# Loads alone on one DMA queue, stores on another, low halves of ctx on VectorE alone, keys of two heads copied from SBUF

## The chip, the cores and the metric

The kernel runs as one program on all eight cores of one Trainium2 chip (two dies of four cores). The time is the device time in microseconds of the slowest core. Engines are called PE (TensorE), DVE (VectorE), ACT (ScalarE), POOL (GpSimd) and SP (SyncE, which here only issues DMAs).

## What is computed

x has 4 x 256 rows of 256 features; each core has 128 of them. The context has 4 x 1601 = 6404 rows, shared by all. The reference, cut to what matters:

```python
q = (layernorm(x) @ Wq + bq) / 4                       # 16 heads of 16
k, v = ctx @ Wkv + bkv
q, k = fq_sym(q, axis=-1), fq_sym(k, axis=-1)          # int8 grid per row and head
v = fq_sym(v, axis=keys)                               # int8 grid per column
attn = fq_unsigned(softmax(q @ k.T))                   # 8-bit grid per row
x = x + tanh(g_xattn) * ((attn @ v) @ Wp + bp)
x = x + tanh(g_ffn) * moe(layernorm(x))                # router softmax, top 8 of 64 experts, plus a shared one
```

## The kernel before, in words

Every core computes the keys and values of all 6404 context rows, then attention for its own 128 rows, then all 64 experts in 16 groups of four. The program is written out by hand, engine by engine, and every engine runs its list in order; semaphores tie them together.

**Key and value stage.** The context is cut in 13 chunks of 512 columns (`NC`, `KC`; the last has 260). For each chunk c: SP loads it into `ctxc[:, c % 2]` (`load`, L321 to L325); ACT rounds it to its high half (`split_high`, L514 to L518); the low half `ctx_lo` is ctxc less ctx_hi, for the first 128 features (512 elements a partition) by DVE (L942 to L945), for the other 128 by POOL (L418 to L421). PE multiplies in three products per pair (`product`, L84 to L86): `project_k` writes `pk`, `project_v` writes `pv`. DVE then quantises the keys (`quantise`, L977 to L995): `amax` (a maximum of 128x1024 from PSUM), `kscale` (a small 128x64 tensor_scalar in SBUF), `kinv` (reciprocal), `kint` (from PSUM), `kq`. POOL splits kq in three bf16 parts (`split_keys`: `kr` L430, `klo` L433), PE turns them (`turn_keys`, L709), ACT copies them from PSUM to `turned` (`take_turned`, L533), and SP stores them to DRAM (`store`, L327 to L330, tensor kT_parts). ACT copies the values to `vT` (`take_v`, L523), DVE takes their maxima `vm` (L1000). DVE's order in loop step c is: quantise(c), a step of the queries' own work for some c, v_maxima(c - 1), split_low(c + 2). PE's is: project_k(c), project_v(c - 1), turn_keys(c - 1). `pk` is one buffer, so project_k(c + 1) waits until kint(c) has read it.

**Order on SP's queue.** One list carries everything: load(c), then store(c - 4), for c from 2 on, and store waits for `turned_taken`. At c = 8 SP waits for `q_taken`, issues three stores of the queries and five small loads, at c = 9 it loads `qT`.

**Attention stage.** `scores` (L776) multiplies qT by kT. Both have 48 rows that matter (16 per part); the tiles have 128 partitions, the other 80 set to zero by POOL memsets (L438, L452). DVE copies each piece of scores from PSUM to `s` with its maximum (L1044; seven pieces a head), ACT takes the exponential to 8 bits (L585), PE turns it (L797), ACT copies (L593), POOL unpacks to bf16 `pT` (L486), PE weighs the values (L814). Each head's keys come from kT_parts by a DMA (`load_head`, L332 to L337). The first ten chunks' keys of heads 0 and 1 are loaded when store(9) has landed; the last three chunks of head 0 come from `turned` by small DMAs (L387); the rest of head 1 waits for all stores (L392 to L395). Between, ACT and POOL round the values (`vint`, L572 and L456), PE turns them (`turn_values`, L759, handed out over the score pieces by VTURNS), ACT keeps them (L578), and POOL unpacks them to `v` (L473) once all stores have landed, because v lies where turned lay. Ahead of that POOL folds the gate into bp and scales Wp (L459 to L463).

**Feed-forward stage** from about 262 us on; only its inputs' place in the lists is touched.

## Time and profile before

| | us |
|---|---|
| Median of 3 runs (lowest, highest) | 329.58 (329.54, 331.03) |
| The profiled execution | 328.02 |
| Its span, slowest core (all cores 316.4 to 325.9) | 325.9 |
| Granted clock of TensorE, mean of that core | 0.947 of 2.4 GHz |

How to read it: the span runs from the first to the last instruction of the slowest core; 2.1 us of the profiled execution's own time lie around it. All times of rows are in microseconds from the span's start, and all rows are of core 0. A group or a timeline row gives in brackets, or behind the bar, the idle time of the engine before it and what ended it.

### The profile page before, as it was taken

How to read it: one execution, taken by the hardware profiler on the slowest of the kernel's cores; microseconds unless marked ns; L12 is line 12 of the kernel's file. 1: busy time of each engine (PE TensorE's matmuls, PEld its weight loads, DVE VectorE, ACT ScalarE, POOL GpSimd, SP SyncE). 2: the span in 40 equal slices, each digit the busy share in tenths (PEclk: the TensorE clock that was granted, in tenths of full speed). 3: DMA queues.
4: the chain of work that ended last, by engine and by line, in shares of the span. 5: the costliest groups of instructions: out<-in, count | busy, mean ns of one | idle time of the engine just before them, and what ended most of it. 6: DMA issues, size and time to landing. Idle time of an engine off the chain costs nothing.

```text
span 325.9 us, 6041 instructions; the slowest of 8 cores (316.4 to 325.9 us)
## 1 busy us (share of the span) xinstructions
PE 263.4 (81%) x2374; PEld 204.8 (63%) x2394; DVE 268.4 (82%) x457; ACT 212.1 (65%) x228; POOL 207.1 (64%) x149
## 2 busy tenths in 40 slices
PE   0659997899949999655788888888888768999996
PEld 0548786788848887332355555555555557878885
DVE  0787996999477998965999999999999996686641
ACT  2423434614153445992999999999999967676632
POOL 0428874775646666949788888778888881362321
PEclk9989999979978999995999999999999975999999
DMA  7740099963997249377488887745551019940000
GB/s 147 199 129 2 9 157 208 200 170 65 174 186 201 97 112 186 105 138 105 82 181 184 181 203 210 172 78 95 86 100 27 0 31 306 403 142 19 0 2 17
DMA packets 22044, 41.63 MB, mean 128 GB/s; under 512 B 3584, under 2 KB 16080, under 8 KB 21248
## 3 DMA queue, kind: packets, MB, share of 16 engines
q1 hardware_dynamic: 22016, 41.25, 56.7%
q8 instruction: 19, 0.31, 0.4%
q14 instruction: 9, 0.07, 0.1%
HBM read 30.95 MB, written 10.16 MB: 126 GB/s over the span
## 4 chain that ended last, share of the span: by engine, by line
DVE 43%; PE 31%; DMA 14%; ACT 6%; issue 3%; SPq 3%; POOL 0%; DVEq 0%; ACTq 0%; POOLq 0%
DVE s L1044 29%; DMA ctxc<-in_ctxT 9%; PE pacc L919 4%; PE pk L84 3%; PE pk L85 2%; PE pk L86 2%; DMA kT_parts<-turned 2%; DMA kT<-kT_parts 2%; PE pgu L86 2%; PE pgu L84 2%; PE pgu L85 2%; PE pv L86 2%; PE pv L84 2%; PE pv L85 2%; ACT e L585 2%
## 5 line engine op out<-in xcount | busy, mean ns | idle before, releaser
L1044 DVE TENSOR_SCALAR_CACHE_REDUCE s<-ps 128x1024 f32<-128x1024 f32 (+2 forms) x112 | 117.9, 1106 | 6.2 <-PE ps L776 6.2
L486 POOL TENSOR_SCALAR pT<-words 128x2048 bf16<-128x2048 uint8 (+1 forms) x56 | 86.8, 1575 | 20.5 <-ACT words L593 20.5
L585 ACT ACTIVATE e<-s,bias,sq 128x6404 uint8<-128x6404 f32 x15 | 85.9, 5725 | 8.2 <-DVE bias L1035 8.2
L776 PE MATMUL ps<-kT,qT 128*128 128x512 bf16 (+1 forms) x188 | 57.9, 382 | 26.4 <-DVE s L1044 11.9
L776 PEld LDWEIGHTS ps<-kT,qT 128*128 128x128 bf16 x208 | 13.4, 98 | 46.6 <-DVE s L1044 27.9
L523 ACT ACTIVATE vT<-pv,bv 128x512 f32<-128x512 f32 (+1 forms) x25 | 15.7, 675 | 41.4 <-PE pv L86 41.4
L430 POOL TENSOR_TENSOR kr<-kq 128x1024 f32<-128x1024 f32 (+1 forms) x13 | 24.3, 1869 | 27.7 <-DVE kq L994 27.6
L84 PE MATMUL pk<-wkv_hi,ctx_hi 128*128 128x256 f32 x94 | 32.8, 349 | 6.3 <-DVE kint L987 6.3
L814 PEld LDWEIGHTS po<-v,pT 128*128 128x128 bf16 (+1 forms) x832 | 27.5, 97 | 10.7 <-DVE pT L1066 2.7
L797 PE MATMUL pw<-ident,e 128*128 128x128 f32 x192 | 30.2, 282 | 3.0 <-ACT e L610 1.7
L797 PEld LDWEIGHTS pw<-ident,e 128*128 128x128 f32 x192 | 24.5, 145 | 12.8 <-ACT e L610 2.3
L420 POOL TENSOR_TENSOR ctx_lo<-ctxc,ctx_hi 128x512 fp32r<-128x512 f32 (+1 forms) x13 | 19.5, 1501 | 17.7 <-ACT ctx_hi L518 17.7
L814 PE MATMUL po<-v,pT 128*128 128x16 bf16 (+1 forms) x832 | 27.8, 171 | 3.0 <-DVE pT L1066 2.5
L518 ACT CAST ctx_hi<-ctxc 128x1024 fp32r<-128x1024 f32 (+1 forms) x13 | 13.1, 1011 | 24.0 <-DMA ctxc<-in_ctxT 24.0
L508 POOL TENSOR_TENSOR act_in<-gu,share 128x256 f32<-128x256 f32 (+1 forms) x17 | 12.0, 712 | 26.0 <-DVE gu L1138 25.9
L85 PE MATMUL pk<-wkv_lo,ctx_hi 128*128 128x256 f32 x94 | 28.5, 304 | 0.0
L86 PE MATMUL pk<-wkv_hi,ctx_lo 128*128 128x256 f32 x94 | 28.4, 302 | 0.0
L433 POOL TENSOR_TENSOR klo<-kr 128x1024 bf16<-128x1024 f32 (+1 forms) x13 | 26.5, 2041 | 1.0
L84 PEld LDWEIGHTS pk<-wkv_hi,ctx_hi 128*128 128x128 f32 x94 | 20.4, 217 | 7.4 <-issue 7.3
L944 DVE TENSOR_TENSOR ctx_lo<-ctxc,ctx_hi 128x512 fp32r<-128x512 f32 (+1 forms) x13 | 13.5, 1039 | 13.7 <-ACT ctx_hi L518 13.7
L1094 DVE TENSOR_TENSOR w_lo<-w,w_hi 128x1024 fp32r<-128x1024 f32 x14 | 17.2, 1233 | 7.8 <-ACT w_hi L633 7.8
L84 PE MATMUL pv<-ctx_hi,wkv_hi 128*128 128x512 f32 (+1 forms) x50 | 20.7, 414 | 0.1
(183 smaller groups left out, 631.3 us busy)
## 6 DMA issues: line engine op xcount, KB each, us to landing
w<-in_experts SPq DMA_DIRECT2D x16, 768.0 KB, 7.9
kT_parts<-turned SPq DMA_DIRECT2D x12, 768.0 KB, 7.6
kT<-kT_parts SPq DMA_DIRECT2D x14, 600.4 KB, 6.4
ctxc<-in_ctxT SPq DMA_DIRECT2D x12, 512.0 KB, 9.2
kT<-kT_parts SPq DMA_DIRECT2D x2, 480.0 KB, 7.0
wkv<-in_Wkv SPq DMA_DIRECT2D x2, 256.0 KB, 7.0
kT_parts<-turned SPq DMA_DIRECT2D x1, 390.0 KB, 7.4
ctxc<-in_ctxT SPq DMA_DIRECT2D x1, 260.0 KB, 4.0
```

The costliest lines, as they stand in the source:

```text
L84: nc.tensor.matmul(out, a_hi, b_hi, start=start, stop=False)
L85: nc.tensor.matmul(out, a_hi, b_lo, start=False, stop=False)
L86: return nc.tensor.matmul(out, a_lo, b_hi, start=False, stop=stop)
L420: pool.tensor_tensor(ctx_lo[:, c % CTXS, 1, 0:width(c)], ctxc[:, c % 2, 1, 0:width(c)], ctx_hi[:, c % CTXS, 1, 0:width(c)].bitcast(F32), A ...
L430: pool.tensor_tensor(flat(kr1[:, b])[:, 0:n], flat(kq[:, b])[:, 0:n], split_view(kq, b)[:, 0:n], ALU.subtract).then_inc(rest_ready, 1)
L433: pool.tensor_tensor(klo[b][:, :, :].rearrange("p i d -> p (i d)")[:, 0:n], flat(kr1[:, b])[:, 0:n], split_view(kr1, b)[:, 0:n], ALU.subtr ...
L486: nc.gpsimd.tensor_scalar(*unpacking(u % 2, g), 1.0, 0.0, ALU.mult, ALU.add).then_inc(unpacked, 1)
L585: nc.scalar.activation(e8[:, u % 2, :], s[:, u % 2, :], ACT.Exp, bias=bias[:, u % 2:u % 2 + 1], scale=sq[:, u:u + 1], accum_out=sums[:, u: ...
L776: mm = nc.tensor.matmul(ps[:, piece_buffer(u, c), b - a:b - a + m], qT[:, u, :], kT[:, u % 2, b:b + m], start=True, stop=True)
L797: mm = nc.tensor.transpose(out[0:m, (t % 4) * P:(t % 4 + 1) * P], ew[:, t * P:t * P + m], ident[:, :])
L814: mm = nc.tensor.matmul(po[:, u * HD:(u + 1) * HD], pT[0:m, u % 2, t, :], v[0:m, u, t, :], start=(t == 16 * order[0]), stop=(t == min(16 * ...
L1044: nc.vector.tensor_scalar(s[:, j, a:a + w], ps[:, piece_buffer(u, c), 0:w], 1.0, None, ALU.mult, ALU.max, accum_out=smax[:, j, c:c + 1]).t ...
```

## The change

What it does, in the order of the program:

- **Layout on the host.** The context is laid out chunk by chunk so that each partition reads one run of 4 KB (before: two of 2 KB), and each half of Wkv one run of 2 KB.
- **Loads.** ctxc has three buffers in place of two (`RAW`). SP's queue holds loads and the small `near` copies only; load(c + 1) still stands behind near(c - 4), which waits for turned_taken. The first chunk comes in two halves, with semaphores of their own (first_in, hi_first, lo_first), and the bias bk on 3 partitions in place of 128.
- **Stores** and the three stores of the queries are issued by ACT, right behind the copy that they follow.
- **Near copies.** Heads 0 and 1 take all their keys from `turned` in SBUF, two DMAs per chunk; nothing of them is read from DRAM. take_turned(c) now also waits for the near copies of chunk c - 2.
- **48 rows.** qT and kT have 48 partitions; the memsets go. bk3 has 3 partitions, and ones is read on 3.
- **ctx_lo** is made by DVE alone, one instruction of 1024 elements a partition; POOL's half goes.
- **Small DVE operations.** qmax, the maxima `amax_near` of chunks 5, 6 and 8 to 11, vcol, and the scaled queries lie in free columns of the PSUM tile pq; sq is worked out from qmax.
- **Order on DVE.** bk3's five operations come ahead of the first ctx_lo; the statistics of x move from ahead of quantise(0) to behind it, h to behind quantise(1), and each of the queries' steps one chunk later; ctx_lo of chunk 2 moves behind quantise(0).
- **PE.** 18 matmuls that nothing reads run ahead of the first product (`warm`).
- **POOL.** The folding of bp and the scaling of Wp move to behind heads 8 and 9 (`SPARE`).
- **VTURNS** turns one tile of values behind each piece of scores from the third on, where before four pieces had none, three one and five two.

The diff, cut to its core:

```diff
+RAW = 3
+NEAR = 2
...
+SPARE = 8
...
+        qmax, amax_near, vcol = pq[:, 0:H], pq[:, 3 * H:7 * H], pq[:, KC - KD:KC]
         pk_first = stages[3]["pk_first"]
...
-        VTURNS = [0] * 4 + [1] * 3 + [2] * 5
+        VTURNS = [0] * 2 + [1] * NC
...
         def _(sp):
...
             def load(c):
-                if c >= 2:
-                    sp.wait_ge(lo0_ready, c - 1)
-                    sp.wait_ge(lo1_ready, c - 1)
-                sp.dma_start(ctxc[:, c % 2, :, 0:width(c)],
-                             ctx_view[:, :, c * KC:c * KC + width(c)]).then_inc(ctx_in[c % 2], 16)
...
-            def store(c):
+                if c >= RAW:
+                    sp.wait_ge(lo_ready, c - RAW + 1)
+                w = width(c)
+                sp.dma_start(ctxc[c % RAW][:, :, 0:w],
+                             io["ctx"][c * D * KC:c * D * KC + D * w].rearrange("(p k n) -> p k n", p=P, k=KD)
+                             ).then_inc(ctx_in[c % RAW], 16)
...
+            def near(c):
...
-                sp.dma_start(kT_d[:, :, :, c * KC:c * KC + width(c)].rearrange("g p t n -> p t g n"),
-                             turned[:, c % 2, :, :, 0:width(c)]).then_inc(stored[c % 2], 16)
...
-            def load_head(u, a=0, b=NK):
+                w = width(c)
+                for u in range(NEAR):
+                    sp.dma_start(kT[:, u, c * KC:c * KC + w],
+                                 turned[u * HD:(u + 1) * HD, c % 2, :, 0, 0:w]).then_inc(near_in[c % 2], 16)
...
+            def load_head(u):
...
-                sp.dma_start(kT[0:QR, u % 2, a:b],
-                             kT_d[g, r:r + HD, :, a:b].rearrange("d t n -> (d t) n")).then_inc(heads_in[u % 2], 16)
+                sp.dma_start(kT[:, u % 2, :],
+                             kT_d[g, r:r + HD, :, :].rearrange("d t n -> (d t) n")).then_inc(heads_in[u % 2], 16)
...
-            load(0)
...
+            first = io["ctx"][0:D * KC].rearrange("(p k n) -> p k n", p=P, k=KD)
+            sp.dma_start(ctxc[0][:, :, 0:D], first[:, :, 0:D]).then_inc(first_in, 16)
...
+            sp.dma_start(ctxc[0][:, :, D:KC], first[:, :, D:KC]).then_inc(ctx_in[0], 16)
...
+            load(2)
...
-            for c in range(2, NC):
+            for c in range(RAW, NC):
...
                 if c >= 4:
-                    store(c - 4)
+                    near(c - 4)
...
-                    sp.wait_ge(q_taken, 1)
...
-                        sp.dma_start(qT_d[:, :, part, :].rearrange("g p n -> p g n"),
...
-                if c == 9:
+                if c == 11:
...
-                    sp.dma_start(qT[0:QR, :, :], qT_d.rearrange("g (h d) t n -> (d t) (g h) n", d=HD)).then_inc(q_loaded, 16)
-            store(NC - 4)
...
-                load_head(u, 0, HEADW)
...
-                sp.wait_ge(turned_taken, c + 1)
...
-                    sp.dma_start(kT[part:QR:PARTS, 0, c * KC:c * KC + width(c)],
...
-                    store(c)
...
-                store(c)
...
-            load_head(1, HEADW)
...
+                    sp.dma_start(qT[:, :, :], qT_d.rearrange("g (h d) t n -> (d t) (g h) n", d=HD)).then_inc(q_loaded, 16)
+            for c in range(NC - 4, NC):
+                near(c)
+            for b in range(2):
+                sp.wait_ge(stored[b], 16 * len(range(b, NC, 2)))
+            for u in range(2, 5):
...
-            load_head(4)
...
         def _(pool):
...
-            def split_low(c):
-                pool.wait_ge(hi_ready, c + 1)
-                pool.tensor_tensor(ctx_lo[:, c % CTXS, 1, 0:width(c)], ctxc[:, c % 2, 1, 0:width(c)],
-                                   ctx_hi[:, c % CTXS, 1, 0:width(c)].bitcast(F32), ALU.subtract).then_inc(lo1_ready, 1)
...
             def split_keys(c):
...
-            split_low(0)
-            split_low(1)
...
-            split_low(2)
             for c in range(NC):
...
-                if c == 1:
...
                 split_keys(c)
-                if 2 <= c < NC - 2:
-                    split_low(c + 2)
-                if 3 <= c < 3 + ZEROS:
-                    at = slice((c - 3) * NK // ZEROS, (c - 2) * NK // ZEROS)
...
+                pool.wait_ge(near_in[b], 16 * NEAR * len(range(b, NC, 2)))
...
+            def fold_gate():
...
+            def scale_wp():
...
+                if u == SPARE:
+                    fold_gate()
+                if u == SPARE + 1:
+                    scale_wp()
...
         def _(act):
             def split_high(c):
-                act.wait_ge(ctx_in[c % 2], 16 * (c // 2 + 1))
+                act.wait_ge(ctx_in[c % RAW], 16 * (c // RAW + 1))
                 if c >= CTXS:
...
-                nc.scalar.copy(ctx_hi[:, c % CTXS, :, 0:width(c)], ctxc[:, c % 2, :, 0:width(c)]).then_inc(hi_ready, 1)
+                at = slice(0 if c else D, width(c))
+                nc.scalar.copy(ctx_hi[:, c % CTXS, :, at], ctxc[c % RAW][:, :, at]).then_inc(hi_ready, 1)
...
                 if c >= 2:
...
-                if c == NC - 1:
...
+                    act.wait_ge(near_in[c % 2], 16 * NEAR * (c // 2))
...
+            def store(c):
+                act.wait_ge(turned_taken, c + 1)
+                act.dma_start(kT_d[:, :, :, c * KC:c * KC + width(c)].rearrange("g p t n -> p t g n"),
+                              turned[:, c % 2, :, :, 0:width(c)]).then_inc(stored[c % 2], 16)
...
+            act.wait_ge(first_in, 16)
+            nc.scalar.copy(ctx_hi[:, 0, :, 0:D], ctxc[0][:, :, 0:D]).then_inc(hi_first, 1)
             split_high(0)
             split_high(1)
...
+            split_high(2)
...
-            split_high(2)
...
             for c in range(NC):
...
                     take_turned(1)
+                    store(1)
                 take_v(c)
+                if c == 1:
...
                     split_high(c + CTXS)
-                if c == 5:
+                if c == 6:
...
+                    act.wait_ge(q_taken, 1)
...
+                        act.dma_start(qT_d[:, :, part, :].rearrange("g p n -> p g n"),
...
                     take_turned(c if c > 1 else 0)
+                    store(c if c > 1 else 0)
             take_turned(NC - 2)
+            store(NC - 2)
...
                     take_turned(NC - 1)
+                    store(NC - 1)
...
         def _(pe):
...
-                pe.wait_ge(lo0_ready, c + 1)
-                pe.wait_ge(lo1_ready, c + 1)
+                if c == 0:
+                    pe.wait_ge(lo_first, 1)
+                else:
+                    pe.wait_ge(lo_ready, c + 1)
                 if c >= 2:
...
+                    if c == 0 and i == 2:
+                        pe.wait_ge(lo_ready, 1)
...
+            def warm(n):
+                for _ in range(n):
+                    nc.tensor.matmul(pv[:, 1, :].rearrange("p (a n) -> p a n", n=P), ones[:, :],
...
+            warm(12)
             pe.wait_ge(w_lo, 1)
+            warm(4)
+            pe.wait_ge(hi_first, 1)
+            warm(2)
...
             for c in range(1, NC + 1):
...
-                if c == 1:
...
+                if c == 3:
                     pe.wait_ge(hT_ready, 1)
...
+                if c == 1:
...
                 project_v(c - 1)
-                if c == 6:
+                if c == 7:
...
                 for c in range(NSC):
-                    if c == 0:
-                        pe.wait_ge(heads_in[u % 2], 16 * (u // 2 + 1 + (u % 2 if u > 1 else 0)))
...
-                        pe.wait_ge(heads_in[1], 32)
+                    if c == 0 and u >= NEAR:
+                        pe.wait_ge(heads_in[u % 2], 16 * (u // 2))
                     if u == 0:
-                        for i in range(TAILS):
...
+                        for n in range(-(-SCS[c][0] // KC), -(-sum(SCS[c]) // KC)):
+                            pe.wait_ge(near_in[n % 2], 16 * NEAR * (n // 2 + 1))
                     scores(u, c)
...
             def split_low(c):
                 dve.wait_ge(hi_ready, c + 1)
-                nc.vector.tensor_tensor(ctx_lo[:, c % CTXS, 0, 0:width(c)], ctxc[:, c % 2, 0, 0:width(c)],
-                                        ctx_hi[:, c % CTXS, 0, 0:width(c)].bitcast(F32), ALU.subtract).then_inc(lo0_ready, 1)
+                at = slice(0 if c else D, width(c))
+                nc.vector.tensor_tensor(ctx_lo[:, c % CTXS, :, at], ctxc[c % RAW][:, :, at],
+                                        ctx_hi[:, c % CTXS, :, at].bitcast(F32), ALU.subtract).then_inc(lo_ready, 1)
...
             weights_low(0)
+            q = Steps(dve, qsteps)
...
+            q.then(nc.vector.tensor_tensor(bkr, bk, hi, ALU.subtract))
...
+            dve.wait_ge(hi_first, 1)
+            nc.vector.tensor_tensor(ctx_lo[:, 0, :, 0:D], ctxc[0][:, :, 0:D], ctx_hi[:, 0, :, 0:D].bitcast(F32),
+                                    ALU.subtract).then_inc(lo_first, 1)
             split_low(0)
-            q = Steps(dve, qsteps)
...
-            q.then(nc.vector.tensor_tensor(bkr[:, :], bk[:, :], hi, ALU.subtract))
...
-            dve.wait_ge(x_in, 16)
-            q.then(nc.vector.bn_stats(stats[:, :], x[:, :]))
-            q.then(nc.vector.bn_aggr(mv[:, :], stats[:, :]))
-            q.then(nc.vector.tensor_scalar(ln[:, 0:1], mv[:, 1:2], LN_EPS, None, ALU.add))
-            assert q.n == VAR1
-            rsqrt_steps(nc, q, root, dve, mv, ln, 1)
...
-            split_low(2)
...
+            def normalise_x():
+                dve.wait_ge(x_in, 16)
+                q.then(nc.vector.bn_stats(stats[:, :], x[:, :]))
+                q.then(nc.vector.bn_aggr(mv[:, :], stats[:, :]))
+                q.then(nc.vector.tensor_scalar(ln[:, 0:1], mv[:, 1:2], LN_EPS, None, ALU.add))
+                assert q.n == VAR1
...
+            def finish_h():
+                rsqrt_steps(nc, q, root, dve, mv, ln, 1)
...
+                peak = amax_near if 5 <= c < NC - 1 and c != 7 else amax
+                if c == 8:
+                    dve.wait_ge(q_taken, 1)
...
-                kst.then(nc.vector.tensor_reduce(amax[:, 0:n * H], ph, AX.X, ALU.max, apply_absolute_value=True))
-                kst.then(nc.vector.tensor_scalar(scale[:, 0:n * H], amax[:, 0:n * H], 1.0 / 127.0, QMIN, ALU.mult, ALU.max))
+                kst.then(nc.vector.tensor_reduce(peak[:, 0:n * H], ph, AX.X, ALU.max, apply_absolute_value=True))
+                kst.then(nc.vector.tensor_scalar(scale[:, 0:n * H], peak[:, 0:n * H], 1.0 / 127.0, QMIN, ALU.mult, ALU.max))
...
                 quantise(c)
...
-                if c == 3:
+                qs = pq[:, D:2 * D]
+                if c == 0:
+                    normalise_x()
+                    split_low(2)
+                if c == 1:
+                    finish_h()
+                if c == 4:
                     dve.wait_ge(q_ready, 1)
...
-                    q.then(nc.vector.tensor_reduce(qmax[:, :], qh, AX.X, ALU.max, apply_absolute_value=True))
-                if c == 4:
-                    q.then(nc.vector.tensor_scalar(qscale[:, :], qmax[:, :], 1.0 / 127.0, 4 * QMIN, ALU.mult, ALU.max))
...
+                    q.then(nc.vector.tensor_reduce(qmax, qh, AX.X, ALU.max, apply_absolute_value=True))
+                if c == 5:
+                    q.then(nc.vector.tensor_scalar(qscale[:, :], qmax, 1.0 / 127.0, 4 * QMIN, ALU.mult, ALU.max))
...
-                    q.then(nc.vector.tensor_scalar(sq[:, :], qscale[:, :], 0.25, None, ALU.mult))
-                if c == 5:
-                    q.then(nc.vector.tensor_tensor(qh, qh, last_axis(qinv[:, :], HD), ALU.mult))
-                    nc.vector.tensor_scalar(qint[:, :], qf[:, :], ROUND, ROUND, ALU.add, ALU.subtract).then_inc(qint_ready, 1)
+                    q.then(nc.vector.tensor_scalar(sq[:, :], qmax, 0.25 / 127.0, QMIN, ALU.mult, ALU.max))
+                if c == 6:
+                    q.then(nc.vector.tensor_tensor(qs.rearrange("p (h e) -> p h e", e=HD), qh, last_axis(qinv[:, :], HD),
+                                                   ALU.mult))
+                    nc.vector.tensor_scalar(qint[:, :], qs, ROUND, ROUND, ALU.add, ALU.subtract).then_inc(qint_ready, 1)
                 if c >= 1:
                     v_maxima(c - 1)
...
-            vs.then(nc.vector.tensor_reduce(vcol[:, :], vm[:, :, :], AX.X, ALU.max))
-            vs.then(nc.vector.tensor_scalar(sv[:, :], vcol[:, :], 1.0 / 127.0, QMIN, ALU.mult, ALU.max))
+            vs.then(nc.vector.tensor_reduce(vcol, vm[:, :, :], AX.X, ALU.max))
+            vs.then(nc.vector.tensor_scalar(sv[:, :], vcol, 1.0 / 127.0, QMIN, ALU.mult, ALU.max))
...
+    ctx = g["ctx_2048"].reshape(NK, D)
...
+        "ctx": np.concatenate([ctx[a:a + KC].T.reshape(KD, P, -1).transpose(1, 0, 2).reshape(-1) for a in range(0, NK, KC)]),
```

## Rows read from the trace of the kernel before

**Rows 1.** The page, part 4: shares of the chain that ended last, by engine.

```profile
DVE 43%; PE 31%; DMA 14%; ACT 6%; issue 3%; SPq 3%; POOL 0%; DVEq 0%; ACTq 0%; POOLq 0%
```

**Rows 2.** Windows: start:end, length, busy per engine (instructions), granted clock, DMA share, GB/s.

```profile
16.79:20.19 3.40, 0.00 (x0) 0.00 (x0) 2.85 (x10) 1.14 (x2) 1.54 (x2) 1.00 0.56 154
20.79:32.84 12.05, 12.05 (x74) 10.78 (x73) 9.56 (x13) 3.62 (x5) 7.45 (x4) 0.86 0.16 45
32.84:123.46 90.62, 81.41 (x660) 71.35 (x659) 77.02 (x87) 37.42 (x43) 60.51 (x38) 0.94 0.72 145
40.00:50.00 10.00, 10.00 (x100) 9.00 (x98) 8.11 (x10) 2.71 (x3) 7.86 (x5) 1.00 1.08 164
101.46:109.19 7.73, 7.73 (x65) 6.73 (x64) 7.57 (x9) 3.55 (x4) 4.41 (x4) 1.00 0.36 93
137.00:139.30 2.30, 2.08 (x14) 1.55 (x15) 2.27 (x8) 2.30 (x3) 2.15 (x5) 1.00 1.12 331
151.00:154.20 3.20, 3.15 (x10) 1.84 (x11) 2.19 (x5) 1.06 (x1) 3.20 (x4) 0.50 0.52 72
197.80:205.38 7.58, 6.16 (x77) 4.10 (x79) 7.54 (x18) 7.41 (x7) 6.20 (x5) 1.00 0.76 187
```

**Rows 3.** Groups by line and shape, DVE, 32.8 to 123.4 us.

```profile
L982 DVE TENSOR_REDUCE amax<-pk 128x64 f32<-128x1024 f32 x10 | 12.2, 1221 | 2.6 <-PE pk L684 2.6
L944 DVE TENSOR_TENSOR ctx_lo<-ctxc,ctx_hi 128x512 fp32r<-128x512 f32 x8 | 9.6, 1195 | 8.7 <-ACT ctx_hi L518 8.7
L983 DVE TENSOR_SCALAR kscale<-amax 128x64 f32<-128x64 f32 x10 | 8.0, 801 | 0.3
...
L1018 DVE TENSOR_SCALAR qint<-qf 128x256 bf16<-128x256 f32 x1 | 1.9, 1866 | 0.0
L1015 DVE TENSOR_SCALAR sq<-qscale 128x16 f32<-128x16 f32 x1 | 1.6, 1596 | 0.0
...
L1011 DVE TENSOR_REDUCE qmax<-qf 128x16 f32<-128x256 f32 x1 | 0.4, 421 | 0.0
```

**Rows 4.** Tile ctx_lo, DVE: ns min/median/max over all thirteen.

```profile
L944 DVE TENSOR_TENSOR ctx_lo<-ctxc,ctx_hi x13: 681/1152/1418, 8.7 to 115.2; 128x512 fp32r<-128x512 f32 x12, 128x260 fp32r<-128x260 f32 x1
```

**Rows 5.** Timeline of DVE: start, duration, instruction, [idle before it <- releaser].

```profile
39.88 1.41 DVE L944 TENSOR_TENSOR ctx_lo<-ctxc,ctx_hi 128x512 fp32r<-128x512 f32 x1
...
118.00 0.20 DVE L983 TENSOR_SCALAR kscale<-amax 128x64 f32<-128x64 f32 x1
...
123.46 0.96 DVE L982 TENSOR_REDUCE amax<-pk 128x48 f32<-128x768 f32 x1 [0.96 <-PE pk L684]
...
129.89 0.99 DVE L1029 TENSOR_SCALAR sv<-vcol 128x2 f32<-128x2 f32 x1
```

**Rows 6.** Timeline of POOL, the same columns.

```profile
38.86 1.89 POOL L430 TENSOR_TENSOR kr<-kq 128x1024 f32<-128x1024 f32 x1 [1.26 <-DVE kq L994]
40.83 2.22 POOL L433 TENSOR_TENSOR klo<-kr 128x1024 bf16<-128x1024 f32 x1
...
143.81 13.15 POOL L473 TENSOR_SCALAR v<-vwords 128x1024 bf16<-128x1024 int8 x13 [4.58 <-DMA kT_parts<-turned]
```

**Rows 7.** The chain of waits in order of time: start, duration, what.

```profile
39.97 10.28 DMA ctxc<-in_ctxT
...
80.28 9.75 DMA ctxc<-in_ctxT
...
136.34 7.38 DMA kT_parts<-turned
...
144.17 6.84 DMA kT<-kT_parts
```

**Rows 8.** Timeline of DVE from 146 us.

```profile
146.88 1.23 DVE L1044 TENSOR_SCALAR_CACHE_REDUCE s<-ps 128x1024 f32<-128x1024 f32 x1 [2.83 <-PE ps L776]
...
152.01 0.96 DVE L1044 TENSOR_SCALAR_CACHE_REDUCE s<-ps 128x772 f32<-128x772 f32 x1 [3.09 <-PE ps L776]
```

**Rows 9.** Timeline of PE: its first matmul.

```profile
10.68 0.55 PE L84 MATMUL pk_first<-wkv_hi,ctx_hi 128*128 128x256 f32 x1 [10.68 <-POOL ctx_lo L420]
```

130 lines of the change are left out of this document (54 added, 76 removed).

## The prediction

> **What bounds the kernel now.** I read the page first: of the chain that ended last DVE carries 43%, PE 31%, and DMA transfers 14% [rows 1]. DVE then is the engine to follow, and a DMA on the chain means that somebody is sometimes kept waiting. A mean over the span hides three stages, so I cut it into windows [rows 2]. From 32.84 to 123.46 us, ten chunks of keys and values, DVE works 77.0 of 90.6 us. In one head of attention (197.80 to 205.38) it works 7.54 of 7.58 us. The feed-forward stage is led by PE, and nothing in it changes. So the change can pay in two places: where DVE idles in the first stage, and between the stages.
>
> In the first stage DVE's groups show the idle time [rows 3]: 8.7 us ahead of ctx_lo, ended by ACT's ctx_hi, which itself waited for a load, and 2.6 us ahead of amax, 0.2 of it before 32.84. The amax at 123.46 adds 0.96 [rows 5]. With rounding that is 12.0 us in all. The chain names the loads: one issued at 39.97 landed after 10.3 us, one at 80.28 after 9.8 [rows 7]. The second stood behind SP's wait for q_taken and eight small issues; the first right behind a store of 768 KB on the same queue. Between the stages DVE has two gaps of 2.83 and 3.09 us [rows 8], both ended by scores whose keys came by DMA: the last stores land 7.38 us after 136.34, and the keys of head 2 land 6.84 us after 144.17 [rows 7].
>
> **How DVE and POOL meet.** Most of the sum hangs on this, so read the two timelines side by side [rows 5, 6]. At 38.86 POOL starts kr, which runs to 40.75. DVE's ctx_lo is reported from 39.88 and ends at 41.29, 0.54 us after kr, and POOL's klo, started at 40.83, takes 2.22 instead of kr's 1.89 for as many elements. A ctx_lo of 512 columns took between 0.68 and 1.42 [rows 4]. So the one that comes second stands still until the other's instruction is over. The same shows in kscale: 0.20 us at 118.00 [rows 5], 0.80 on average [rows 3]. amax, which reads PSUM, shows no such stretch: ten of them average 1.22, and the 123.46 one, of 768 columns, took 0.96. The Trainium skill (SBUF — State Buffer, the reading of its diagram) says that a VectorE operation with two SBUF inputs, or in a two-port mode, and GpSimd share a port pair under an exclusive lock. By that the rows are no accident of this trace, and work moved from POOL to DVE can still be stopped by POOL.
>
> **The change, part by part.** All sums are against the profiled execution, 328.0 us (span 325.9).
>
> (A) *Start, up to amax of chunk 2 at 32.84.* The first product runs at 10.68, after POOL's half of ctx_lo [rows 9]. Afterwards half a chunk is enough, but five bk3 operations stand ahead of it (0.42 each, like qmax of the same 256 columns [rows 3]) and wait for ident, behind the same 768 KB of loads. I give the first product no gain; but nothing waits for bk3 inside it and the clock is up, so I estimate amax(0) at 16.5 instead of 20.79. Then DVE does what lay before: the statistics and h (2.85 us of work from 16.79 to 20.19 [rows 2]), ctx_lo of chunk 2 (1.2) and 0.6 more of ctx_lo of chunk 3, now beside POOL's key parts, for which I add 1.5 of waits. With the 9.56 us that DVE works between 20.79 and 32.84 [rows 2] that is 15.7: amax of chunk 2 at 32.2. A gain of 0.6; I take **1**. Bounds: -1 (one more wait of kr's length) and +4 (the whole early start is kept). The 18 warming matmuls run while PE has nothing to read.
>
> (B) *Chunks 2 to 11.* The work is 90.6 - 12.0 = 78.6 us. **ctx_lo:** kr ends 1.97 us after kq does, the two vm take 1.2 (kr starts at 38.86, ctx_lo at 39.88), so DVE waits 0.8 and then works 1.1 for 1024 columns: 1.9. Eight of these and a short one of 1.4 are 16.8, against 9.6 [rows 3] and about 1.15 [rows 4]: **+6.0**. Lower bound 1.2 each, no wait: 0. Upper bound 3.9, behind klo as well: +24. I take the middle because in the rows the start falls inside kr with 0.8 us to spare. In steps 4 and 6 the queries' two operations (0.42 each) use up that spare, and ctx_lo slips behind klo: I add **+1.5** for both. **kscale:** for chunks 5, 6 and 8 to 11 it reads PSUM, a case that this trace lacks; the bounds are 0.20 and 0.80, and I take 0.2, as amax doesn't stretch: six times 0.6, **-3.6**. **sq** goes from 1.60 to 0.2 and **qint** from 1.87 to 0.45, by the same reasoning: **-2.8**. Work: 79.7 us, 8.0 a chunk. So what ctx_lo costs on DVE is about paid by the PSUM operands, and the gain is the idle time.
>
> How much idle is left? PE needs 7.73 us for a chunk when it never stops [rows 2], just under DVE, so the two will brush, and the short last chunk will keep DVE waiting as before (0.96). The loads: SP's queue no longer carries stores or the wait for q_taken, but load(c + 1) stands behind near(c - 4), hence behind turned_taken, as it stood behind store. It is needed almost two chunks later, some 13 us, against the 10.3 that a late one took; nearly all should be in time. I put 2.2 us of idle. B takes 81.9 instead of 90.6: **8.7**. ACT gets 16 DMA issues; it is busy 3.55 of 7.73 us [rows 2], so they hide, unless an issue blocks: then split_high and take_v queue behind it, and PE waits for them. POOL loses the memsets and its ctx_lo; it idled anyway.
>
> (C) *From chunk 12 to the first score copy.* sv takes 0.99 beside klo [rows 5], 0.2 from PSUM: **+0.8**. Against it, turn_values(0) now stands behind the third score piece and waits for chunk 12's turned copy, which ACT makes only after store(11)'s issue and a first rounding of vT; DVE will miss about **0.7**. Net 0.1.
>
> (D) *Between the stages.* Call T the start of the score copies, 131.0 before (sv ends at 130.88 [rows 5], a short reciprocal follows). Heads 0 and 1 need no DRAM, so DVE runs through to T + 15.0. Head 2 needs all stores. Store(11) is issued at about T + 1 and store(12) at T + 4; before, both were issued by T + 5.3 and landed 7.38 later, at T + 12.7 [rows 7]. Taking the last at T + 8.7 (the smaller store alone at the same rate, behind the end of the larger), 6.84 for the load of head 2 and 0.9 to the first copy, head 2 starts at T + 16.5: a stall of 1.5 instead of 5.9 [rows 8] and a short one behind it. Gain **4.6**, bounds 3 and 6. POOL's unpacking of the values (13.15 us from 143.81 [rows 6]) starts 4 us earlier against T, and head 3, whose weighing needs it, 4.6 earlier: it stays hidden.
>
> (E) *The rest.* A head stays at 7.58 us. Folding bp and scaling Wp are 2.15 us of POOL [rows 2], which has 1.38 free in each of heads 8 and 9: hidden. The score matmuls have as many columns as before: nothing.
>
> Sum: 1 + 8.7 + 0.1 + 4.6 = 14.4. 328.0 - 14.4 = 313.6 for the profiled execution; the median of the runs shown lies 1.6 above it, so **315.2**. Chance **0.60**.
>
> **Rivals.** (1) *The DMA engines bind the first stage* (0.17). Between 40 and 50 us their share is 1.08 at 164 GB/s [rows 2]. A chunk moves 512 + 768 + 96 KB, 1.41 MB, 8.6 us at that rate, against DVE's 8.0: 6 us over ten chunks, less 1 counted as load waits, so **320**. Against it: at 101.46 the share is 0.36. The Trainium skill (DMA: Bandwidth & Descriptors, Issuing engines are not separate DMA queues) says that transfers of two issuers run on the same 16 engines and interleave; by that the second queue adds no bandwidth, and this rival's time is what comes of it.
>
> (2) *DVE and POOL lock each other out longer* (0.12): ctx_lo comes late, behind klo, in most chunks, 1.1 net each over eight, and the start is at its lower bound: 315.2 + 9 + 2, **326**. For it: PE and DVE are within 0.3 us a chunk, so any wait shifts the order.
>
> (3) *Better than counted* (0.07): no idle left, start at +4, no stall for head 2: 315.2 - 2.2 - 3 - 1.5 = **308.5**.
>
> (4) *Slower: the clock falls in the attention stage* (0.04). Place: heads 2 to 15, with 48 rows of the array in use. In 151.00 to 154.20, after DVE and PE had waited for keys, the granted clock was 0.50, the lower level of 1.2 GHz [rows 2, 8]. One head takes PE 6.16 us at 1.00, so 12.3 at 0.50 against DVE's 7.58: 4.7 for each of 14 heads, 66 us, **381**. It decides from a mean clock under 0.81, and ends slower than before from about 0.71. Against it: the 80 rows dropped held only zeros, and the turning and weighing matmuls are unchanged.
>
> **Numbers.** The range 307 to 323 takes in the forecast with its bounds (A -1 to 4, idle 0 to 6, D 3 to 6), rival 1 and rival 3; outside are rival 4 and most of rival 2. Faster by over 0.5%: all but rival 4 and a tail of rival 2, 0.93; within 0.5% (about what a measurement of this kernel can tell from no change) 0.03; slower 0.04.
>
> **What would show it.** Right: amax of chunk 2 near 32; ten chunks in 82 us with under 3 us of DVE idle; ctx_lo near 1.9, kscale of the six chunks at 0.2; head 2's first copy 16.5 us after head 0's; 7.58 us a head. Wrong: ctx_hi waiting for loads for over 4 us in all (rival 1), ctx_lo near 3 us (rival 2), a clock under 0.9 from 160 to 250 us (rival 4).

## The result, and the profile after

The kernel after takes **380.13 us** (median of 4 runs, 379.71 to 381.31) against 330.3 for the kernel before on the same chip: a ratio of 1.154, interval 1.150 to 1.158. The forecast was 315.2 us with a range of 307 to 323. It is slower by 50 us where 15 less were expected, and rival 4 of the prediction, the clock in the attention stage, is what happened. Some executions, of any of these kernels, run slower with the cores of one die at a lower granted clock; from here on all medians and ratios leave those out, and a ratio compares with the kernel before on the same chip.

The clock that the throttle granted in 40 slices of the span (tenths), from the page of the kernel before:

```profile
PEclk9989999979978999995999999999999975999999
```

And four lines of the page of the kernel after: the same clock, the shares of the chain that ended last, and the groups of the copies that wait for the score matmuls and of the score matmuls themselves.

```profile
PEclk9589999999999975555555555555555556699999
...
PE 76%; DVE 9%; DMA 7%; ACT 3%; SPq 2%; issue 2%; ACTq 0%; POOL 0%; DVEq 0%; POOLq 0%
...
L1069 DVE TENSOR_SCALAR_CACHE_REDUCE s<-ps 128x1024 f32<-128x1024 f32 (+2 forms) x112 | 122.8, 1109 | 51.7 <-PE ps L786 51.7
...
L786 PE MATMUL ps<-kT,qT 48*128 48x512 bf16 (+1 forms) x208 | 100.8, 592 | 4.2 <-DMA kT<-turned 3.5
```

The chain has turned over: PE carries 76% where it had 31% and DVE 43% [rows 1], and DVE's copies wait 51.7 us for scores. Where the clock went shows in windows of the kernel after (the columns of rows 2).

```profile
120.00:137.00 17.00, 14.53 (x125) 11.01 (x123) 12.50 (x23) 10.91 (x14) 11.78 (x7) 1.00 0.49 96
137.00:138.00 1.00, 1.00 (x5) 0.23 (x4) 1.00 (x1) 1.00 (x2) 0.82 (x1) 0.71 1.17 156
138.00:142.00 4.00, 0.57 (x2) 0.17 (x2) 1.26 (x4) 3.58 (x3) 0.00 (x0) 0.50 1.09 123
...
200.00:250.00 50.00, 50.00 (x330) 22.40 (x329) 35.49 (x72) 35.04 (x28) 30.35 (x20) 0.50 0.58 125
250.00:310.00 60.00, 60.00 (x436) 27.06 (x435) 42.98 (x85) 39.55 (x32) 33.47 (x25) 0.50 0.23 42
...
330.00:378.00 48.00, 44.81 (x253) 36.85 (x250) 26.59 (x53) 27.32 (x54) 14.91 (x19) 1.00 0.29 94
```

The clock is full up to 137 us, falls to 0.50 at the start of attention, and stays there until the last scores are done at 310, with PE busy for all of 50 and all of 60 us. The kernel before also fell to 0.50 there once, in 151.00 to 154.20 [rows 2], but was at 1.00 again by 156. A head now takes longer: on DVE's timeline, from the maximum of head 1 to that of head 15, 14 heads apart,

```profile
155.46 0.16 DVE L1074 TENSOR_REDUCE nmax<-smax 128x1 f32<-128x7 f32 x1
...
310.78 0.16 DVE L1074 TENSOR_REDUCE nmax<-smax 128x1 f32<-128x7 f32 x1
```

155.32 us pass, 11.1 a head, against 7.58 [rows 2].

The first stage brought nothing either, taken as a whole. DVE's groups there, 36.4 to 124.9 us, to be held against rows 3:

```profile
L952 DVE TENSOR_TENSOR ctx_lo<-ctxc,ctx_hi 128x1024 fp32r<-128x1024 f32 x9 | 14.8, 1645 | 4.5 <-ACT ctx_hi L498 4.5
...
L1000 DVE TENSOR_REDUCE amax<-pk 128x64 f32<-128x1024 f32 x4 | 4.9, 1223 | 2.6 <-PE pk L682 2.6
...
L1001 DVE TENSOR_SCALAR kscale<-pq 128x64 f32<-128x64 f32 x6 | 1.3, 225 | 0.2
...
L1043 DVE TENSOR_SCALAR qint<-pq 128x256 bf16<-128x256 f32 x1 | 0.4, 425 | 0.0
L1039 DVE TENSOR_SCALAR sq<-pq 128x16 f32<-128x16 f32 x1 | 0.2, 174 | 0.0
```

The small operations on PSUM came out as forecast (0.22, 0.43 and 0.17 us), ctx_lo a little better (1.65 for 1.9). But the time is gone elsewhere: the amax of chunk 2 starts at 36.42 and not at 32.2, the ten chunks behind it take 88.4 us and not 81.9 (before: 90.6), and sv starts at 131.48, where before it started at 129.89 [rows 5]. PE's timeline around one bias matmul tells one reason:

```profile
54.66 0.27 PE L85 MATMUL pk<-wkv_lo,ctx_hi 128*128 128x256 f32 x1
54.77 0.28 PE L86 MATMUL pk<-wkv_hi,ctx_lo 128*128 128x256 f32 x1
54.98 0.28 PE L682 MATMUL pk<-bk,ones 3*128 3x256 bf16 x1
55.19 0.50 PE L84 MATMUL pv<-ctx_hi,wkv_hi 128*128 128x512 f32 x1
```

On 128 rows, a matmul of 256 columns starts 0.11 to 0.12 us after the one before it. Into the 3-row one and out of it the steps are 0.21 us each. There are four in a chunk. The chain shows another, a load of ctx that was issued late and landed late:

```profile
70.47 0.58 SPq L335
...
71.09 0.59 SPq L335
...
71.72 0.89 SPq L377
...
72.65 1.51 SPq L377
...
75.66 13.75 DMA ctxc<-in_ctx
```

L335 is near, L377 the five loads for later stages; the load behind them lands at 89.4, after 13.75 us. And from 128 us on, the same view shows the start of attention waiting for the near copies of chunk 11's keys:

```profile
132.41 0.58 SPq L335
...
133.03 8.96 DMA kT<-turned
...
142.08 1.01 PE ps L786 x2
```

### The profile page after: what moved, and what is told of

The parts are those of the page before. It is cut to its first block, busy times and chain, and to the rows that moved or that the text cites. A ratio compares the mean times of both kernels' runs of the same rounds, so it can differ in the third digit from the quotient of the medians.

```text
span 378.3 us, 6079 instructions; the slowest of 8 cores (374.4 to 378.3 us)
## 1 busy us (share of the span) xinstructions
PE 354.0 (94%) x2412; PEld 219.0 (58%) x2412; DVE 272.3 (72%) x458; ACT 214.5 (57%) x229; POOL 184.9 (49%) x129
## 4 chain that ended last, share of the span: by engine, by line
PE 76%; DVE 9%; DMA 7%; ACT 3%; SPq 2%; issue 2%; ACTq 0%; POOL 0%; DVEq 0%; POOLq 0%
PE ps L786 24%; PE pw L807 13%; PE po L824 5%; PE pacc L926 4%; DMA ctxc<-in_ctx 4%; PE pk L84 4%; PE pt L707 3%; DMA kT<-turned 2%; PE pv L84 2%; PE pk L85 2%; PE pk L86 2%; PE pv L86 2%; PE pv L85 2%; PE pk L682 2%; PE pgu L86 2%; PE pgu L84 2%
## 5 line engine op out<-in xcount | busy, mean ns | idle before, releaser
L1069 DVE TENSOR_SCALAR_CACHE_REDUCE s<-ps 128x1024 f32<-128x1024 f32 (+2 forms) x112 | 122.8, 1109 | 51.7 <-PE ps L786 51.7
L786 PE MATMUL ps<-kT,qT 48*128 48x512 bf16 (+1 forms) x208 | 100.8, 592 | 4.2 <-DMA kT<-turned 3.5
L807 PEld LDWEIGHTS pw<-ident,e 128*128 128x128 f32 x192 | 34.1, 214 | 36.6 <-issue 35.1
L807 PE MATMUL pw<-ident,e 128*128 128x128 f32 x192 | 51.9, 426 | 1.0 <-ACT words L588 0.6
L503 ACT ACTIVATE vT<-pv,bv 128x512 f32<-128x512 f32 (+1 forms) x25 | 15.7, 675 | 51.1 <-PE pv L86 50.4
L786 PEld LDWEIGHTS ps<-kT,qT 48*128 48x128 bf16 x208 | 16.1, 110 | 29.7 <-issue 17.9
L416 POOL TENSOR_TENSOR klo<-kr 128x1024 bf16<-128x1024 f32 (+1 forms) x13 | 29.0, 2232 | 1.0
L588 ACT COPY words<-ps 65x128 uint32<-65x128 uint32 x14 | 3.7, 261 | 41.3 <-PE ps L807 41.3
L952 DVE TENSOR_TENSOR ctx_lo<-ctxc,ctx_hi 128x1024 fp32r<-128x1024 f32 (+2 forms) x13 | 19.4, 1489 | 5.6 <-ACT ctx_hi L498 5.6
L84 PEld LDWEIGHTS pk<-wkv_hi,ctx_hi 128*128 128x128 f32 x94 | 18.1, 193 | 8.5 <-issue 4.6
L1119 DVE TENSOR_TENSOR w_lo<-w,w_hi 128x1024 fp32r<-128x1024 f32 x14 | 17.2, 1232 | 7.9 <-ACT w_hi L628 7.8
L512 ACT COPY turned<-pt 128x1536 uint32<-128x1536 uint32 (+1 forms) x13 | 18.1, 1393 | 7.5 <-PE pt L707 5.9
```

What stands on the lines that cost most here:

```text
L84: nc.tensor.matmul(out, a_hi, b_hi, start=start, stop=False)
L416: pool.tensor_tensor(klo[b][:, :, :].rearrange("p i d -> p (i d)")[:, 0:n], flat(kr1[:, b])[:, 0:n], split_view(kr1, b)[:, 0:n], ALU.subtr ...
L786: mm = nc.tensor.matmul(ps[:, piece_buffer(u, c), b - a:b - a + m], qT[:, u, :], kT[:, u % 2, b:b + m], start=True, stop=True)
L807: mm = nc.tensor.transpose(out[0:m, (t % 4) * P:(t % 4 + 1) * P], ew[:, t * P:t * P + m], ident[:, :])
L952: nc.vector.tensor_tensor(ctx_lo[:, c % CTXS, :, at], ctxc[c % RAW][:, :, at], ctx_hi[:, c % CTXS, :, at].bitcast(F32), ALU.subtract).then ...
L1069: nc.vector.tensor_scalar(s[:, j, a:a + w], ps[:, piece_buffer(u, c), 0:w], 1.0, None, ALU.mult, ALU.max, accum_out=smax[:, j, c:c + 1]).t ...
```

## The experiments

Seventeen kernels, of which e5, e9, e16 and e17 were run once. "Zero rows" means that the operand is made wider with rows of zeros, so that the results stay the same.

### How many rows the score matmuls use

`e1_rows128` gives the score matmuls back their 80 zero rows and keeps the rest of the change:

```
-            ("qT", [QR, H, P], BF16),      ("kT", [QR, 2, NK], BF16)
+            ("qT", [ROWS, H, P], BF16),    ("kT", [ROWS, 2, NK], BF16)     ROWS = 128
+            pool.memset(qT ..., 0)         # and kT in six pieces, at the start
```

> The kernel after, with its score matmuls on 128 rows again (rows 48 to 127 of qT and kT set to zero by POOL in the first microseconds, where it idles). Theory R, the number of rows that the score matmuls use decides the granted clock: clock 1.0 through the attention stage, DVE leads it again at 7.6 us a head, 315 to 328 us in all. Theory S, the clock was lost in PE's idle gaps between the stages (134 to 142 us) and, once lost, doesn't come back while PE is kept as busy as this: the gaps stay, so the clock stays at 0.50 and the time over 370. Theory D, what costs is the change between matmuls on few rows and on 128, each of which holds PE up, and the clock is only its company: 315 to 328 too; it is told from R by the kernel before with 48 rows.

Measured: 330.17 us, ratio 0.998 (0.994 to 1.001). All 50 us are back, with the clock at 0.98 from 150 to 250 us: theory R, 2 us above its range. The groups of the score matmuls, to be held against the 592 ns above:

```profile
L794 PE MATMUL ps<-kT,qT 128*128 128x512 bf16 (+1 forms) x208 | 64.4, 388 | 21.8 <-DVE s L1077 11.6 <-DMA kT<-turned 5.7
```

`e4_before48` is the reverse: the kernel before, its keys and queries laid out and zeroed as they were, with only the reading cut.

```
-  mm = nc.tensor.matmul(ps[...], qT[:, u, :],    kT[:, u % 2, b:b + m], ...)
+  mm = nc.tensor.matmul(ps[...], qT[0:QR, u, :], kT[0:QR, u % 2, b:b + m], ...)
```

> The kernel before, with nothing changed but that the score matmuls read rows 0 to 47 of qT and kT, not all 128. Theory R: clock 0.50 from about 130 us to the end of the heads, PE leads at 11 to 12 us a head, 375 to 395 us. Theory S: PE's gaps are as they were, so the clock comes back at 154 us as before, and the time is that of before within 2%. Theory D: clock 1.0, but each of the 14 changes of rows in a head costs PE 0.1 us, 6.2 + 1.4 = 7.6 us a head, so 330 to 340 us.

Measured: 378.07 us, ratio 1.142 (1.134 to 1.150). One edit of two operands makes the slowdown, without anything else of the change. Nothing that comes before the scores differs from the kernel before, so gaps that the change opened between the stages are not the cause.

`e5_rows64` and `e9_rows96` are e1 with ROWS = 64 and 96.

> The changed kernel with its score matmuls on 64 rows (rows 48 to 63 of queries and keys zero, written by POOL early on). Theory H (it is the number of rows in use that lets the granted clock fall; 48 gave 380, 128 gave 330): 64 rows is half of the array and is still too few, 365 to 381 us with the clock at .50 through most of the attention stage. Theory G (only rows that do not fill a group of 32 are bad, as 48 does not and 64 and 128 do): 330 us and clock 1.00. Theory L (the clock follows the share of rows in proportion): between, 350 to 370 us, with the clock going up and down.

> The changed kernel with its score matmuls on 96 rows (rows 48 to 95 zero). 48 and 64 rows gave 380 and 385 us, 128 rows gave 330. Theory H2 (what counts is more than half of the rows): 330 us. Theory H4 (only the full array keeps the clock in this stage, or the share counts and 96 is in between): 340 to 381 us.

Measured: 384.81 and 331.22 us. The granted clock from the pages of e4, e5, e9 and e1, in this order:

```profile
PEclk9999999899699995555555555555555556599999
```
```profile
PEclk9599699999999975555555555555555556599999
```
```profile
PEclk9657999999999999979799979997998955999999
```
```profile
PEclk9656999999999999959799999999999975999999
```

48 and 64 rows hold 0.50 through the stage (e5 at 385 us is even above theory H's 381), 96 and 128 don't. So it is not that 48 doesn't fill groups of 32 rows (64 does), and neither the clock nor the time follows the rows in proportion. In e9 and e1 the clock falls in the gaps at the start of attention as in the kernel before, and comes back. In e9 it falls again for some us several times, to 0.93 in the mean from 150 to 250 us (0.91 to 0.95 over the eight cores, for 0.98 to 1.00 in e1), and costs no time that one run shows, as DVE leads there.

Few rows can act in two ways: by what share of the work uses them, or by PE's going over to them and back, once for each score piece. Three kernels part these, all from the kernel before.

```
e15, e16, ahead of each score piece:
+  nc.tensor.matmul(ps[:, piece_buffer(u, c), 0:16], qT[0:QR, u, :], kT[0:QR, u % 2, a:a + 16], ...)
                                     # e16: qT[0:P], kT[0:P]
e17, the first matmul of a piece on 48 rows, the second on 128:
+  ..., qT[0:QR if b == a else P, u, :], kT[0:QR if b == a else P, u % 2, b:b + m], ...
```

> The kernel before (scores on 128 rows) with one extra score matmul of 16 columns on 48 rows ahead of each of the 112 score pieces, into columns that the piece then overwrites. So PE goes over to 48 rows and back as often as with all scores on 48 rows, but the 48-row work is 2 or 3 per cent of the scores' columns. Theory M (what costs is the going over: each change between a matmul on 64 rows or fewer and one on 128 lets the array run empty, about 0.1 to 0.15 us at full clock as round the 3-row bias matmul, and that emptying pulls the clock down): 345 to 380 us, granted clock mostly .50 in the stage. Theory C (what counts is how much of the work is on few rows): 330 to 334 us, clock .9 to 1.0.

> The control: the same extra matmul of 16 columns on 128 rows. Both theories: 330 to 332 us.

> The kernel before with the first matmul of each score piece on 48 rows and the second on 128: half of the score columns are on few rows, with as many changes as with all of them. Theory M: 370 to 380 us, as with all on 48 rows. Theory C: between, 330 to 360 us, above all nearer 330 if a share decides.

Measured: 334.0 us for e15, ratio 1.001 (0.997 to 1.005); 336.26 for the control and 365.04 for e17, beside 334.0 for the kernel before on that chip. The window 150 to 250 us of e15 and of e17:

```profile
150.00:250.00 100.00, 88.78 (x978) 58.18 (x993) 96.42 (x204) 94.43 (x78) 80.82 (x58) 0.98 0.67 139
```
```profile
150.00:250.00 100.00, 98.41 (x670) 49.86 (x670) 76.32 (x157) 72.29 (x55) 62.52 (x43) 0.59 0.54 118
```

Going over 112 times and back costs nothing that can be measured here and leaves the clock at 0.98, so theory M is out. In e17 7 of a head's 13 score matmuls, 56% of its columns, are on 48 rows. Its 365 us lie in neither theory's range (M 370 to 380, C 330 to 360): the more of the work runs on few rows, the slower, but about half of it already costs 31 us, where all of it costs 47 in e4. On the other cores of e17 the clock of this window is between 0.60 and 0.81. Whether it is the share of the work or the length of one stretch on few rows that counts, these kernels don't tell apart.

e17 also shows how the clock moves within one head. Five windows of its slowest core:

```profile
204.00:209.00 5.00, 5.00 (x17) 2.65 (x17) 3.62 (x8) 4.26 (x2) 5.00 (x3) 0.50 0.95 192
209.00:210.00 1.00, 1.00 (x8) 0.43 (x7) 0.98 (x2) 1.00 (x1) 0.19 (x1) 0.89 0.57 227
210.00:212.00 2.00, 2.00 (x41) 1.38 (x40) 1.86 (x3) 0.85 (x2) 0.00 (x0) 1.00 0.03 12
212.00:213.00 1.00, 0.92 (x18) 0.57 (x17) 1.00 (x3) 0.72 (x3) 0.30 (x1) 0.81 0.00 0
213.00:219.00 6.00, 6.00 (x20) 3.02 (x19) 4.20 (x11) 5.16 (x4) 5.90 (x4) 0.50 0.79 135
```

PE is busy for 14.92 of these 15 us. The clock is 0.50 up to 209, 1.00 from 210 to 212, when matmuls that weigh the values (on 65 and 128 rows) run between the scores, and at 0.50 again from 213. So it falls without a gap in PE's work, and comes back without one.

### The bias matmul

`e2_bias128` makes only the bias matmul 128 rows deep, with the bias broadcast to all of them; `e3_both128` does this and e1 together.

```
-  mm = nc.tensor.matmul(out[:, i, :], ones[0:PARTS, :], bk3[:, :], ...)      bk3: [PARTS, D]
+  mm = nc.tensor.matmul(out[:, i, :], ones[:, :], bk3[:, :], ...)            bk3: [P, D]
```

> The kernel after, with only the bias matmul of the keys back on 128 rows (bk3 and ones), the scores left at 48. In the trace after, PE needs 8.64 us a chunk and 0.28 us more around each of the 52 bias matmuls on 3 rows than before. If the change of rows costs that, a chunk takes PE about 7.7 us again and the first stage ends 8 to 11 us earlier; the attention stage stays at clock 0.50, so 369 to 373 us. If the 8.64 us have another cause (ctx_lo on DVE, late loads), under 3 us are gained: 377 to 381.

> Both on 128 rows: scores and bias. By theory R and the cost of changing rows: the gains of both add, 307 to 320 us, which is what my sum gave for the rest of the change (315). By S: over 360.

Measured: 377.12 (ratio 1.139, 1.132 to 1.146) and 325.8 us (0.981, 0.972 to 0.989): 3.0 less than after, 4.4 less than e1. Both miss the gain that I expected (369 to 373 and 307 to 320), and e2 lies at the edge of what I had for another cause, 377 to 381. One reason is that the wider load made the start later: amax(0) at 19.73 in e2 against 17.85. `e6_zero_bias` therefore keeps the 3-row load, and POOL writes zeros below it.

> The changed kernel with score matmuls on 128 rows, and the bias matmul on 128 rows too, of which 125 are zeros that POOL writes at the start, so that the bias still comes as three rows by the small load and DVE's chain on it stays as short. Both theories take the chunk at 7.6 us and not 8.6. Theory B (the bias's broadcast to 128 rows held up the start of the run with the real 128-row bias, by 2 us in amax(0), 19.73 against 17.85): 323 to 325 us, 2 below that run's 326. Rival (the start is waited for elsewhere, as the pace of the chunks is set by the loads of ctx): 326 us, no gain over that run.

Measured: 324.8 us, 0.981 (0.971 to 0.992), 5.4 less than e1; amax(0) starts at 16.23. The gain over e3 is within the spread. PE's timeline, a chunk of e6:

```profile
58.89 0.28 PE L88 MATMUL pk<-wkv_hi,ctx_lo 128*128 128x256 f32 x1
59.01 0.28 PE L691 MATMUL pk<-bk,ones 128*128 128x256 bf16 x1
59.04 0.36 PE L86 MATMUL pk<-wkv_hi,ctx_hi 128*128 128x256 f32 x1
```

The steps are 0.12 and 0.03 us, for 0.21 and 0.21 with 3 rows: 0.27 saved, four times a chunk, 1.1 us. Where PE is the bound a chunk takes 7.53 to 7.66 us (the ctx_lo of e6 start at 59.69, 67.22 and 74.88), and 8.64 in the kernel after (its amax at 63.93, 72.57 and 81.21). The first of these two chunks of e6:

```profile
59.69:67.22 7.53, 7.52 (x64) 6.46 (x63) 7.29 (x12) 5.09 (x5) 4.67 (x2) 1.00 1.09 202
```

Yet the ten chunks from the amax of chunk 2 to that of chunk 12 take 87.4 us in e6 and 87.6 in e1. From 32 to 125 us DVE waits 3.2 us for PE's keys instead of 6.9, but 10.3 for ctx_hi instead of 5.7: late loads took back what the bias matmuls gave. What e6 gains on e1 lies ahead of them, as the amax of chunk 2 starts at 33.04 and not at 36.71.

### The loads and the near copies

`e7_near_first` is e6 with the last four stores issued by SP behind the near copies.

```
             for c in range(NC - 4, NC):
                 near(c)
+                sp.dma_start(kT_d[...], turned[:, c % 2, ...]).then_inc(stored[c % 2], 16)
```

> The run before with the last four stores of turned keys issued by SP behind the copies for heads 0 and 1 instead of by ACT ahead of them. Theory N (the copies for heads 0 and 1 land late because each store of 384 KB is ahead of them on the DMA engines; PE stood still 3.5 us for the last of them): 2.5 to 3.5 us less than the run before, 321. Rival (POOL's unpacking of v waits for the stores, which now end later, or the copies are slow because they have few and short pieces): within 1 us of the run before.

Measured: 320.9 us, 0.969 (0.959 to 0.978), 3.9 less than e6, though the two ratios' intervals overlap. It is not theory N's gain: the last near copy takes 8.78 us, in e6 6.25, and from the end of sv to the end of the span it is 195.5 us, in e6 194.7. The ten chunks are shorter, 82.7 us for 87.4. In its profile SP waits 77.7 us at near for ACT's turned keys, and between 32 and 125 us ACT waits 15.6 for loads. `e10_near_lag` issues near one load later; `e11_near_act` has ACT issue it for chunks 0 to 8.

```
e10:         if c >= 5:                       e11, in ACT's store(c):
                 near(c - 5)                       for u in range(NEAR): act.dma_start(kT[0:QR, u, ...], turned[...])
```

> The 322 us version (zero rows for scores and bias, last four stores behind the near copies) with each chunk's two near copies issued one load later on SP, so that SP no longer stands before a load to wait for the keys of four chunks back. Theory Q (the loads of ctx come late because SP waited 77.7 us for ACT's turned, and no load was free to be issued until then; DVE and ACT then wait for them): ACT's wait for ctxc falls from 23.7 to under 8 us, the stage ends 5 to 6 us earlier, 316 to 317 us. Rival E (the loads take 10 us because the DMA engines are full, 0.83 to 0.91 busy in the stage): they come as late as before, within 1.5 us of 322.

> The 322 us version with the near copies of chunks 0 to 8 issued by ACT ahead of its stores and none of them by SP, which then only loads. Theory Q: 316 to 317 us, as with the near copies one load later, less what 1.2 us of issuing on ACT for a chunk costs (ACT is idle half of the stage: nothing). Rival E: within 1.5 us of 322.

Measured: 318.5 us for e10 (two executions, no ratio), and 318.75 for e11, 0.961 (0.955 to 0.968). ACT's group of ctx_hi, 32 to 125 us, in e7, e10 and e11:

```profile
L510 ACT CAST ctx_hi<-ctxc 128x1024 fp32r<-128x1024 f32 (+1 forms) x9 | 9.0, 1003 | 15.6 <-DMA ctxc<-in_ctx 15.5
```
```profile
L510 ACT CAST ctx_hi<-ctxc 128x1024 fp32r<-128x1024 f32 (+1 forms) x9 | 9.0, 1002 | 0.8 <-DMA ctxc<-in_ctx 0.8
```
```profile
L508 ACT CAST ctx_hi<-ctxc 128x1024 fp32r<-128x1024 f32 (+1 forms) x9 | 9.0, 1001 | 0.0
```

The wait goes as theory Q said: what was late was the issue, behind near on SP's queue. But only 2.5 and 2.2 us come of it, not 5 to 6. From chunk 2's amax to chunk 12's it takes 87.4 us in e6, 82.7 in e7, 82.6 in e10 and 80.0 in e11, and most of that came already in e7, whose edit touches no load. One reason is that another wait took the place of the one for loads. ACT's copies of the turned keys, which need a buffer that a store has finished with, in e7 and e10, and a step of e10's chain:

```profile
L524 ACT COPY turned<-pt 128x1536 uint32<-128x1536 uint32 x12 | 17.3, 1440 | 7.0 <-PE pt L721 5.4 <-issue 1.6
```
```profile
L524 ACT COPY turned<-pt 128x1536 uint32<-128x1536 uint32 x12 | 17.3, 1446 | 13.3 <-DMA kT_parts<-turned 6.9 <-PE pt L721 5.4 <-issue 1.0
```
```profile
66.48 20.89 DMA kT_parts<-turned
```

A store of 768 KB took 20.89 us to land, and ACT stood 6.9 us for it. This is one profile of one core each, so the split among the three kernels is not settled.

### Who does ctx_lo

Half of ctx_lo of chunks 3 to 12 goes back to POOL, on e6, e10 and (below) e13.

```
+  pool.tensor_tensor(ctx_lo[:, c % CTXS, 1, 0:w], ctxc[c % RAW][:, 1, 0:w], ctx_hi[:, c % CTXS, 1, 0:w] ..., ALU.subtract)
```

> The run with zero rows for scores and bias, and half of ctx_lo of chunks 3 to 12 given back to POOL, behind its klo, as in the kernel before (1.3 us of POOL for a chunk, 0.6 us of DVE saved). Theory P (DVE was to be the bound at 8.2 us a chunk, and it is PE or the loads at 7.6 instead): within 1 us of the run with the zero rows, or slower by 1 to 3 us where DVE and POOL meet at their port. Rival D (DVE's ctx_lo, slipped behind klo, 2 to 2.9 us in the slow instances, is what keeps the pace above 7.6 in some chunks): 2 to 6 us faster.

> The version with the near copies one load later, and half of ctx_lo of chunks 3 to 12 given back to POOL as in the kernel before. Theory P (PE at 7.6 us for a chunk is the bound once the loads come in time; DVE with all of ctx_lo needs 7.3 or less): within 1.5 us of the version it is made from. Rival D (with the loads in time DVE is the bound, and ctx_lo by DVE alone costs): 3 to 6 us faster than it.

> The same with half of ctx_lo of chunks 3 to 12 by POOL, as in the kernel before. Theory P (with loads and bias out of the way PE's 7.6 us a chunk binds, so it matters little who does ctx_lo): within 1.5 us of the run before. Rival D (ctx_lo by DVE alone costs what it adds to DVE, 0.6 us a chunk): 3 to 6 us faster than it.

Measured: e8 322.7 us, 0.972 (0.963 to 0.980), against e6's 324.8 and 0.981; e12 316.6 (two executions), 0.955 (0.944 to 0.966), against e10's 318.5; e14 319.0, 0.963 (0.954 to 0.972), against e13's 320.4 and 0.969. Each time the half given back is faster, by 2.1, 1.9 and 1.4 us, and each time that is within the spread: e8 and e14 overlap with their bases, and e10 has no interval. So ctx_lo on DVE alone, which is in the change's name, saves nothing and may cost about 2 us. Of the expectations, e8's 2.1 touches rival D's range, and none of the three reaches the 3 us that D asks for once the loads are in time.

### The last chunk's keys

`e13_own_last` is e11 with the turned keys of chunk 12 in the free raw buffer, so that ACT doesn't wait for chunk 10's store, and with that copy ahead of ACT's first rounding of the values.

```
+  nc.scalar.copy(last.bitcast(U32), pt[...])      # last: a view of ctxc2, once ctx_lo of chunk 11 is done
```

> The 318.75 us version (zero rows, near copies by ACT ahead of the stores, last four stores behind the near copies) in which the turned keys of the last chunk go to the free third raw buffer, not into the buffer that chunk 10's store still reads, ahead of ACT's first rounding of v. Theory T (the forecast's gain of 4.6 us at the start of attention was lost because turned(12) waited until 122.04 for the store of chunk 10 and head 0's copy of it then took 7.98 us until 132.69, while PE stood): head 0's last copy lands by 129 to 130, 315 to 316.5 us. Rival (the near copy lands no sooner, as store 11 is under way on the DMA engines, or head 2's rows come late instead): within 1 us of 318.75.

Measured: 320.39 us, 0.969 (0.961 to 0.977), against e11's 0.961: no gain, the rival. The chain of e13 has, for the same copy,

```profile
128.24 7.49 DMA kT<-ctxc
135.78 0.61 PE ps L810
```

after 7.98 in e11. PE starts 12.0 us after sv (123.81), against 13.5 in e11. What was gained ahead of the copy is about 1.5 us and within the spread of the runs; the copy's own 7.5 us stay.

## Why the prediction was wrong, step by step

**(E) is the step that failed**: "The score matmuls have as many columns as before: nothing." They cost 47 to 50 us, as e4 (this step alone, 378) and e1 (all but this step, 330) show from both sides. Rival 4 named place, level and mechanism, and its total, 381, fits to a microsecond, but with a chance of 0.04, and partly by luck. It priced a head at 12.3 us, where 11.1 were measured; 14 heads of 3.5 us are 49 and not 66. And it stood on 315.2, where the rest of the change gives 330. The two errors cancel. The argument against it, "the 80 rows dropped held only zeros, and the turning and weighing matmuls are unchanged", was the fault: rows that hold only zeros keep the clock up (e1, and 48 of them almost as well in e9), and half of the score matmuls on 48 rows are enough to pull it down, though the turning and weighing matmuls are unchanged (e17).

The Trainium skill (TensorE: Matmul & The Clock Gate, Why this matters for your kernels) says that a single matmul on 32 rows takes as long as one on 128. By it step (E) would stand. In a whole stage the traces don't agree: the group of score matmuls averages 592 ns on 48 rows and 388 in e1, as the clock does not stay the same.

**(B), PE's 7.73 us for a chunk**, was taken from a kernel whose bias matmul has 128 rows. With 3 rows PE needs 8.64 and is the bound where the loads are in time, and the ten chunks took 88.4 us instead of 81.9. The step left out the term, 1.1 us a chunk. Over the whole kernel it measures 5.4 us (e6 against e1), but not where I would have booked it: 3.7 us come ahead of chunk 2, and the ten chunks don't get shorter, 87.4 for 87.6. The Trainium skill (TensorEngine Tiling (Array Packing), Key Properties) says that changing the tiling mode makes TensorE drain. I take the 3-row and the 128-row matmul to be in different modes of the configurations that it lists. The spacing round the 3-row matmuls agrees, 0.21 us for 0.12 and 0.03; e15 puts no price on it where PE has time to spare.

**(B), "nearly all should be in time"**, was wrong too, and with the bias on 128 rows this is what held the ten chunks up. I wrote that load(c + 1) stands behind near(c - 4), and held 13 us to be enough. Loads took up to 13.75, and in e6 ACT waited 17.2 us for them. e10 and e11 take the wait away by the order of issue alone, and the ten chunks then take 82.6 and 80.0 us. Rival 1 took 164 GB/s for the DMA engines' bound and got 8.6 us a chunk. That is not the bound: e6 moved 202 GB/s in the window above, and e11's chunks take 8.0. The engines are not out of it, though: where the loads are in time a store keeps ACT waiting (e10). In B the DVE terms held: kscale, sq and qint at the values that I took from amax's rows, ctx_lo at 1.65 for 1.9. My 16.8 for ctx_lo was added up wrongly, eight times 1.9 and 1.4 are 16.6; nothing hangs on it.

**(A)** forecast amax(0) at 16.5 and 15.7 us from there to the amax of chunk 2. The kernel after has 17.85 and 18.6, so 36.42 instead of 32.2. With the bias on 128 rows the second stretch is 16.8 in e2, e6, e7, e10 and e11: of the 4.2 us that are missing the 3-row bias is 1.8, 1.1 is work that I sized too small, and the rest is the late amax(0), which lies between 14.9 and 17.7 in e6, e7, e10, e11 and e13.

**(C)** held: sv takes 0.16 us for 0.99.

**(D)**, 4.6 us at the change of stages, didn't come. I held that DVE runs through from T on, as heads 0 and 1 need no DRAM, and that the first copy of head 2 starts at T + 16.5. It starts at T + 24.4 in the kernel after, 20.4 in e6, 22.3 in e7, 18.7 in e10 and 23.1 in e11, against 21.0 before. DVE doesn't wait for head 2's keys any more in these five; it waits inside head 0, for the last near copies. The near copies of 48 KB have a median of 6.7 us to landing in the kernel after, and the one on the chain, chunk 11's, took 8.96, issued at the same time as a store of 768 KB. In the chains of e7, e10, e11, e12 and e13 the last near copy takes 8.78, 4.52, 7.98, 5.43 and 7.49 us, and from the end of sv to the end of the span it is 195.5, 192.1, 196.7, 192.5 and 194.7, where the kernel before has 195.0 (325.9 - 130.88). So up to 3 of the 4.6 us come where that copy is quick, and next to none where it is slow. This is read from one profile of each; what makes the copy slow is open, as no kernel was run without the stores.

In sum the change without its two row counts is worth what e6 shows, about 2% (324.8 us, against 331.8 for the kernel before on that chip), and with near out of the loads' way about 4% (e11). Of the 14.4 us forecast, the ratios give 6 without the reordering and 13 with it (0.981 and 0.961 of 330); (B) then is as forecast (80.0 to 82.6 us for the ten chunks, 81.9 forecast), and (A) and (D) fall short.

## What to carry to other kernels

Count the array's rows, not only its columns: before you cut zero rows out of a matmul that fills a stage, look at the granted clock of that stage, and try it at more than one row count: here 96 rows were enough, and 64 were not. The durations in a trace hold for the clock that was granted while it was taken: if a change may lower the clock, every PE duration of that stage is in doubt, and the stage has to be priced at the lower level too. And look at what an issuing queue stands behind when it comes to a load: an issue that waits for something four chunks back makes a late load. When you have removed one wait, look for the next one behind it before you count the gain, as with e6 and e10.

## What I had not expected of the hardware

- The granted clock with scores on 48, 64, 96 and 128 rows: 0.50, 0.50, 0.93 and 0.98 from 150 to 250 us on the slowest core; times 378 to 380, 385, 331 and 330 us. With half of the score matmuls on 48 rows: 0.59 and 365.
- At 0.50 the clock did not come back for 170 us though PE was busy nearly without a gap, while in e9 and e1 it came back within the first heads, with PE busy less (87.2 and 85.5 of 100 us).
- No gap is needed for the fall. In e17 the clock went from 1.00 to 0.50 at about 213 us, after 9 us in which PE was busy for all but 0.08 us, and it had come up to 1.00 among the weighing matmuls three us earlier. With all scores on 48 rows it didn't come up there.
- The near copies, of up to 48 KB from SBUF to SBUF, took 2.4 to 11.5 us to land in the kernel after, 6.7 in the median. A load of 512 KB took 8.6 us in the median and 13.75 at most, and a store of 768 KB took 20.89 us once in e10.
